# One gate product and one transpose in place of four products, in a gated cross-attention and expert layer

## The edit

TensorE makes one product in step 7 (F in the tokens' columns). VectorE adds the gate to it (`acol`) and keeps F in `gt[1]`; TensorE turns `acol` by a transpose inside `second` of the same step. The scan is as before. `MT` is turned back by TensorE behind the first scores of step 2; VectorE subtracts it from the kept value in step 3, and ScalarE takes the exponential at the end of step 2. The exponential in step 0 is gone, and the table load that it had brought is written there by hand. The log-gate (L863 before) now stands ahead of the scaling of the second sequence in VectorE's step 6.

```diff
 # ScalarE, step 0, behind gelu(u_, NS - 1, True)
-    act.wait_ge(mx_d.sem, mx_d.at(m, 4))
-    act.activation(em[:, :], FM[:, :], ACT.Exp, scale=-1.0).then_inc(em_a.sem, 1)
+    act.preload_act_table_set("natural_log_exp_and_others")
 # ScalarE, step 3
-    act.wait_ge(em_p.sem, em_p.at(m, 1))
-    act.activation(emt[:, :], G[:, 480:512], ACT.Copy).then_inc(em_s.sem, 1)
 # ScalarE, step 2, behind decays(m, ((3, range(8)),))
+    act.wait_ge(em_d.sem, em_d.at(m, 1))
+    act.activation(emt[:, :], emx[:, :], ACT.Exp).then_inc(em_s.sem, 1)
 # VectorE, step 3, ahead of weighted(m, 0)
+    dve.wait_ge(em_p.sem, em_p.at(m, 1))
+    tt(emx[:, :], gt[:, 1, :], G[:, 480:512], ALU.subtract).then_inc(em_d.sem, 1)
 # VectorE, step 7
     dve.wait_ge(lf_p.sem, lf_p.at(p, 1))
+    tt(acol[:, :], G[:, 320:352], gb[:, 0:HB], ALU.add).then_inc(mx_d.sem, 1)
+    dve.tensor_copy(gt[:, 1, :], G[:, 320:352]).then_inc(mx_d.sem, 1)
+    dve.wait_ge(lf_p.sem, lf_p.at(p, 2))
     dve.tensor_copy(aT[:, :], G[0:HB, 64:192]).then_inc(mx_d.sem, 1)
     dve.tensor_tensor_scan(MT[:, :], aT[:, :], aT[:, :], -3.0e38, ALU.max, ALU.max)
-    tt(FM[:, :], G[0:HB, 192:320], MT[:, :], ALU.add).then_inc(mx_d.sem, 1)
-    tt(acol[:, :], G[:, 320:352], gb[:, 0:HB], ALU.add).then_inc(mx_d.sem, 1)
 # VectorE, step 6
-    scaled(m, 1)
     stt(gt[:, 3, :], gb[:, HB:], 0.0, gt[:, 2, :], ALU.min, ALU.subtract).then_inc(lf_d.sem, 1)
+    scaled(m, 1)
     residual(m, 1)
 # TensorE
+def turn(q):
+    pe.wait_ge(mx_d.sem, mx_d.at(q, 2))
+    pe.transpose(G[0:HB, 64:192], acol[:, :], ident[:, :]).then_inc(lf_p.sem, 1)
 def second(n, i, q=None):          # between its products lora2(.., 1, 1) and lora2(.., 0, 1)
+    if q is not None:
+        turn(q)
 # TensorE, step 2, behind scores(m, 0, t)
+    pe.wait_ge(mx_d.sem, mx_d.at(m, 4))
+    pe.transpose(G[:, 480:512], MT[:, :], ident[0:HB, 0:HB]).then_inc(em_p.sem, 1)
 # TensorE, step 3
-    pe.transpose(G[:, 480:512], em[:, :], ident[0:HB, 0:HB]).then_inc(em_p.sem, 1)
 # TensorE, step 7
     pe.wait_ge(lf_d.sem, lf_d.at(p, 1))
-    lf = gt[:, 3, :]
-    mm(G[:, 320:352], ntri[:, :], lf, True, True)
-    mm(G[0:HB, 64:192], gb[:, 0:HB], ident[:, :], True)
-    mm(G[0:HB, 64:192], lf, ntri[:, :], False, True)
-    mm(G[0:HB, 192:320], lf, tri[:, :], True, True).then_inc(lf_p.sem, 1)
+    mm(G[:, 320:352], ntri[:, :], gt[:, 3, :], True, True).then_inc(lf_p.sem, 1)
-    second(t, i - 2)
+    second(t, i - 2, p if i == 7 and ok(p) else None)
 # SyncE, spread_m: the store of MT
-    sp.wait_ge(mx_d.sem, mx_d.at(n, 3))
+    sp.wait_ge(mx_d.sem, mx_d.at(n, 4))
```

More of the change, by code:

```diff
@@ L94, in flamingo_kernel @@
         identh = sb("identh", [P, P], F16)
-        tri = sb("tri", [P, P])
         ntri = sb("ntri", [P, P])
@@ L112, in flamingo_kernel @@
         MT = sb("MT", [HB, P])
-        FM = sb("FM", [HB, P])
-        em = sb("em", [HB, P])
+        emx = sb("emx", [P, HB])
         emt = sb("emt", [P, HB])
@@ L173, in flamingo_kernel @@
         qt_p, qt_h, qt_l = cnt("qt_p", 2), cnt("qt_h", 2), cnt("qt_l", 2)
-        gat_p, gat_s, gat_e, lf_d, lf_p = cnt("gat_p", 1), cnt("gat_s", 2), cnt("gat_e", 2), cnt("lf_d", 1), cnt("lf_p", 1)
+        gat_p, gat_s, gat_e, lf_d, lf_p = cnt("gat_p", 1), cnt("gat_s", 2), cnt("gat_e", 2), cnt("lf_d", 1), cnt("lf_p", 2)
         mx_d = cnt("mx_d", 4)
-        em_a, em_p, em_s = cnt("em_a", 1), cnt("em_p", 1), cnt("em_s", 1)
+        em_d, em_p, em_s = cnt("em_d", 1), cnt("em_p", 1), cnt("em_s", 1)
         dec_a, dec_g = cnt("dec_a", 4), cnt("dec_g", 4)
@@ L348, in body @@
                 if isinstance(t, int) and t == -2:
-                    for tile, v in ((ident, 0.0), (tri, 1.0), (ntri, -1.0), (mhalf, -0.5), (euler, 2.718281828459045)):
+                    for tile, v in ((ident, 0.0), (ntri, -1.0), (mhalf, -0.5), (euler, 2.718281828459045)):
                         pool.memset(tile[:, :], v).then_inc(c_pool.sem, 1)
@@ L354, in body @@
                         pool.memset(rev[:, :, e:e + 1], float(NE - e)).then_inc(c_pool.sem, 1)
-                    pool.wait_ge(c_pool.sem, 7 + NE)
+                    pool.wait_ge(c_pool.sem, 6 + NE)
                     pool.affine_select(out=ident[:, :], in_=ident[:, :], compare_op=ALU.not_equal, fill=1.0, base=0,
                                        pattern=[[-1, P]], channel_multiplier=1).then_inc(c_pool.sem, 1)
[L358 to L361, removed]
+                    pool.affine_select(out=ntri[:, :], in_=ntri[:, :], compare_op=ALU.is_ge, fill=0.0, base=0,
+                                       pattern=[[1, P]], channel_multiplier=-1).then_inc(c_pool.sem, 1)
+                    pool.wait_ge(c_pool.sem, 8 + NE)
                     pool.tensor_copy(identh[:, :], ident[:, :]).then_inc(c_pool.sem, 1)
@@ L496, in body @@
                         if ok(m):
-                            if past(m - 1):
-                                act.wait_ge(em_p.sem, em_p.at(m - 1, 1))
-                            act.wait_ge(mx_d.sem, mx_d.at(m, 4))
-                            act.activation(em[:, :], FM[:, :], ACT.Exp, scale=-1.0).then_inc(em_a.sem, 1)
+                            act.preload_act_table_set("natural_log_exp_and_others")
                         if ok(u_):
@@ L523, in body @@
                         c_high(m, 4)
-                    if i == 3 and ok(m):
-                        act.wait_ge(em_p.sem, em_p.at(m, 1))
-                        if past(m - 1):
-                            act.wait_ge(po_d[1].sem, po_d[1].at(m - 1, 2))
-                        act.activation(emt[:, :], G[:, 480:512], ACT.Copy).then_inc(em_s.sem, 1)
                     if i == 0 and ok(t):
@@ L562, in body @@
                         decays(m, ((3, range(8)),))
+                        act.wait_ge(em_d.sem, em_d.at(m, 1))
+                        if past(m - 1):
+                            act.wait_ge(po_d[1].sem, po_d[1].at(m - 1, 2))
+                        act.activation(emt[:, :], emx[:, :], ACT.Exp).then_inc(em_s.sem, 1)
                     if i == 6 and ok(p):
@@ L767, in body @@
                                 .then_inc(xo_d.sem, 1)
+                    if i == 3 and ok(m):
+                        dve.wait_ge(em_p.sem, em_p.at(m, 1))
+                        if past(m - 1):
+                            dve.wait_ge(em_s.sem, em_s.at(m - 1, 1))
+                        tt(emx[:, :], gt[:, 1, :], G[:, 480:512], ALU.subtract).then_inc(em_d.sem, 1)
                     if i in (3, 4) and ok(m):
@@ L786, in body @@
                         dve.wait_ge(lf_p.sem, lf_p.at(p, 1))
+                        if past(p - 1):
+                            dve.wait_ge(dec_a.sem, dec_a.at(p - 1, 4))
+                        tt(acol[:, :], G[:, 320:352], gb[:, 0:HB], ALU.add).then_inc(mx_d.sem, 1)
+                        dve.tensor_copy(gt[:, 1, :], G[:, 320:352]).then_inc(mx_d.sem, 1)
+                        dve.wait_ge(lf_p.sem, lf_p.at(p, 2))
                         dve.tensor_copy(aT[:, :], G[0:HB, 64:192]).then_inc(mx_d.sem, 1)
-                        dve.wait_ge(mx_d.sem, mx_d.at(p, 1))
+                        dve.wait_ge(mx_d.sem, mx_d.at(p, 3))
                         if past(p - 1):
@@ L792, in body @@
                             .then_inc(mx_d.sem, 1)
-                        dve.wait_ge(mx_d.sem, mx_d.at(p, 2))
-                        if past(p - 1):
-                            dve.wait_ge(em_a.sem, em_a.at(p - 1, 1))
-                        tt(FM[:, :], G[0:HB, 192:320], MT[:, :], ALU.add).then_inc(mx_d.sem, 1)
-                        if past(p - 1):
-                            dve.wait_ge(dec_a.sem, dec_a.at(p - 1, 4))
-                        tt(acol[:, :], G[:, 320:352], gb[:, 0:HB], ALU.add).then_inc(mx_d.sem, 1)
                     if i == 7 and ok(m):
@@ L811, in body @@
                             if isinstance(t, int) and t == 0:
-                                dve.wait_ge(c_pool.sem, 11 + NE)
+                                dve.wait_ge(c_pool.sem, 9 + NE)
                             router(t, False)
@@ L857, in body @@
                                ALU.subtract).then_inc(qt_l.sem, 1)
-                    if i == 6 and ok(m):
-                        scaled(m, 1)
                     if i == 6 and ok(p):
@@ L944, in piece, with second @@
                 return last
-            def second(n, i):
+            def turn(q):
+                pe.wait_ge(mx_d.sem, mx_d.at(q, 2))
+                apart(pe, q, passed)
+                pe.transpose(G[0:HB, 64:192], acol[:, :], ident[:, :]).then_inc(lf_p.sem, 1)
+            def second(n, i, q=None):
                 pe.wait_ge(hi_a.sem, hi_a.at(n, 2 * i + 1))
@@ L970, in body @@
                 if isinstance(t, int) and t == -2:
-                    pe.wait_ge(c_pool.sem, 11 + NE)
+                    pe.wait_ge(c_pool.sem, 9 + NE)
                 if isinstance(t, int) and t == 0:
@@ L985, in body @@
                         last.then_inc(z2_p.sem, 1)
-                    if i == 3 and ok(m):
```

(18 more changed lines are left out.)

## The computation

```python
# _mlstm_forward(q, k, v, ...), per pair of sequences; x is 32 x 128 x 512, 16 heads
log_f = log_sigmoid(fg)
log_f_cum = concatenate([0, cumsum(log_f)])
log_fg = where(tril, log_f_cum[i + 1] - log_f_cum[j + 1], -inf)
log_D = log_fg + ig[j]
max_log_D = max(log_D, axis=-1)
C = (q @ k.T) / sqrt(dh) * exp(log_D - max_log_D)
normalizer = maximum(abs(C.sum(-1)), exp(-max_log_D))
h = (C / (normalizer + 1e-6)) @ v          # then a norm per head
...
x = x + tanh(g_xattn) * mlstm(layernorm(x), ctx, ctx)
x = x + tanh(g_ffn) * ffn(layernorm(x))    # two experts of low rank (LoRA) out of eight, gelu
```

## Baseline

| | before |
|---|---|
| median of 3 runs | 1197.13 us (1196.6 to 1199.78) |
| profiled execution | 1196.63 us, span 1194.9 us |
| TensorE (PE) busy | 1098.6 us, 92% |
| VectorE (DVE) busy | 1011.3 us, 85% |
| ScalarE (ACT) busy | 815.8 us, 68% |
| GpSimd (POOL) busy | 316.0 us, 26% |
| chain that ended last | PE 50%, DVE 28%, issue 10%, ACT 8%, DMA 2% |
| granted TensorE clock | 0.998 of full speed |

### One profiled run, no edit

One profiled execution on the slowest core, in us unless ns is written; L12 is line 12 of the kernel. 1 busy time (PEld: TensorE's weight loads), 2 busy tenths in 40 slices (PEclk: granted clock), 3 DMA queues, 4 the chain that ended last, 5 costly groups with the idle time before them and its releaser, 6 DMA issues.

```text
span 1194.9 us, 33196 instructions
## 1 busy us (share of the span) xinstructions
PE 1098.6 (92%) x12496; PEld 811.8 (68%) x12496; DVE 1011.3 (85%) x2018; ACT 815.8 (68%) x1816; POOL 316.0 (26%) x231
## 2 busy tenths in 40 slices
PE   2239999999999999999999999999999999999997
PEld 1126777777777777777777776767777676767764
DVE  5787988889898988989898898989889898988754
ACT  3658676767768767775867777586777768677442
POOL 2323231412323231232323123232313223221200
PEclk9999999999999999999999999999999999999999
DMA  6832040312104030310303131030303103020000
GB/s 230 302 94 85 19 143 20 113 46 91 50 18 140 18 123 35 105 36 18 140 18 123 35 106 44 17 132 18 123 35 106 53 22 119 0 90 19 1 19 18
DMA packets 42773, 87.41 MB, mean 73 GB/s; under 512 B 6256, under 2 KB 15088, under 8 KB 42096
## 3 DMA queue, kind: packets, MB, share of 16 engines
q1 hardware_dynamic: 42736, 86.91, 21.4%
HBM read 78.25 MB, written 8.65 MB: 73 GB/s over the span
## 4 chain that ended last, share of the span: by engine, by line
PE 50%; DVE 28%; issue 10%; ACT 8%; DMA 2%; POOL 1%; SPq 0%; DVEq 0%; ACTq 0%; POOLq 0%
PE hid L900 23%; PE y L900 16%; PE u_lora L900 4%; PE ring L900 4%; DVE hid L593 3%; DVE hid L595 3%; ACT gv_h L446 2%; ACT hid L424 2%; PE gates_av L900 2%; DVE x L667 2%; DVE uc L659 2%; DVE st L648 2%; DVE qT_l L856 2%; DVE gv_l L605 2%; DVE gv_l L602 2%
## 5 line engine op out<-in xcount | busy, mean ns | idle before, releaser
L900 PE MATMUL hid<-xT_h,w_h 128*128 128x256 f16 x1024 | 280.0, 273 | 2.6 <-ACT hid L424 0.9
L900 PE MATMUL hid<-xT_h,w_l 128*128 128x256 f16 x1024 | 279.6, 273 | 0.0
L900 PE MATMUL hid<-xT_l,w_h 128*128 128x256 f16 x1024 | 279.6, 273 | 0.0
L424 ACT ACTIVATE hid<-hid,b1s 128x256 f32<-128x256 f32 x512 | 205.9, 475 | 65.2 <-DVE gv_l L605 39.6
L900 PE MATMUL y<-w_l,gv_h 128*128 128x512 f16 x512 | 194.0, 379 | 0.0
L900 PE MATMUL y<-w_h,gv_h 128*128 128x512 f16 x512 | 194.0, 379 | 0.0
L900 PE MATMUL u_lora<-a,gv_h 128*128 128x128 f16 x1024 | 150.5, 220 | 11.5 <-DVE xoo L759 6.7
L466 ACT ACTIVATE decay<-decay,acol 128x128 f32<-128x128 f32 x512 | 154.3, 386 | 6.4 <-DMA decay<-mscr 6.2
L444 ACT ACTIVATE gv_h<-hid 128x512 f16<-128x512 f32 x128 | 80.1, 625 | 109.5 <-DVE hid L593 109.4
L900 PE MATMUL y<-w_h,gv_l 128*128 128x512 f16 x512 | 149.2, 380 | 0.0
L404 POOL TENSOR_TENSOR st<-st,mhalf 128x16 f32<-128x16 f32 x32 | 102.4, 3199 | 158.8 <-DVE st L650 158.8
(11 more groups left out here) (187 smaller groups left out, 2426.1 us busy)
## 6 DMA issues: line engine op xcount, KB each, us to landing
decay<-mscr SPq DMA_DIRECT2D x64, 512.0 KB, 5.5
xin<-in_x SPq DMA_DIRECT2D x16, 512.0 KB, 3.4
kin<-in_ctx_T SPq DMA_DIRECT2D x16, 512.0 KB, 8.7
vin<-in_ctx_tok SPq DMA_DIRECT2D x16, 512.0 KB, 3.4
xres<-in_x SPq DMA_DIRECT2D x16, 512.0 KB, 8.0
out<-xoo SPq DMA_DIRECT2D x16, 512.0 KB, 2.8
hid<-in_w1t SPq DMA_DIRECT2D x2, 1024.0 KB, 10.0
xoo<-in_w2t SPq DMA_DIRECT2D x2, 1024.0 KB, 10.1
```

The source lines that it names most:

```text
L424: act.activation(hid[:, int(second), i % 2, k * T:(k + 1) * T], H[i % 2][:, k * T:(k + 1) * T], ACT.Gelu_apprx_tanh, bias=b1s[:, 2 * i + k ...
L900: return pe.matmul(out_, l, r, start=start, stop=stop, skip_group_check=True)
```

## Forecast, written ahead of the run

TensorE, busy 68.14 of 69.4 us a pair, was taken to bound the kernel in most steps, but VectorE and GpSimd in step 7. Sixteen pairs, 16 x (0.1 - 0.17) = -1 us, gave 1196.3 us, between 1190.5 and 1200.5 us.

## On the chip

The edit saved 0.75% of the run time.

The changed kernel takes 1188.81 us (median of 6 runs, 1187.18 to 1190.23) against 1197.2 us for the kernel before in the same session (1196.6 to 1199.78). The ratio is 0.9925 with a 95% interval of 0.9913 to 0.9937: the change makes the kernel 0.75% faster, 8.4 us. The forecast was no measurable difference, 1196.3 us, and a range whose low end was 1190.5 us.

A forecast was written before the change was run, and what follows sets the result against it.

The forecast's parts named there:

- The transpose: Maxima's transpose in TensorE-bound step 3: costs 0.17 us there; behind step 2's first scores it falls into a 0.37 us wait.
- Step 7, the chain said to grow by 0.1 us: VectorE and GpSimd chain to the normalization: the log-gate ahead of the scaling L659 lengthens it by about 0.1 us.
- The saved products: TensorE, step 7: near 0.9 us a pair saved, but it becomes a longer wait for ScalarE's cast L446.
- The way to the other side: Step 7: late transpose holds VectorE's scan beyond 635.4, normalization 0.4 us a pair later, about 1202 us; chance of slower 0.20.
- The exponential and the table load: ScalarE, step 0: the 0.31 us exponential goes, but later casts end in slack; the preload stands where the table load was.

## Review

### Why the prediction was wrong, and where it was right

**The main cause.** More than half of the gain in a period is the transpose of the running maxima, taken out of a stretch in which TensorE sets the time. Moved alone in the kernel before, from step 3 to behind the first scores of step 2, it made the kernel 3.4 us faster (1193.38 against 1196.79 us, ratio 0.9968, interval 0.9957 to 0.998) and the period 0.26 us shorter, of 0.50 us that the whole change takes off it (69.30 to 68.80). The rest of the period is 0.11 us in step 7 and 0.10 to 0.12 us at the end of step 4. Over the loop these make 6.4 of the 7.5 us by which the profiled span fell; 1.1 us lie in the start and the end and aren't explained.

**Where the sum failed.** The prediction added 0.1 us for step 7 and took off 0.17 us for the transpose, 0.07 us a pair or 1 us in all (from 1197.13 us this gives 1196.0 or 1196.1, where it states 1196.3). The period measured fell by 0.50 us. The largest error is the term for step 7, which had the wrong sign (0.21 us); then comes a pause of 0.1 us at the end of step 4, which the sum did not have; then the transpose, taken for too little by 0.09 us.

**The transpose: right mechanism, wrong size.** The prediction said that the transpose would fall into a wait of TensorE for VectorE in step 2, and put 0.17 us on it, its length in the chain. This term of the sum was mis-sized: moved alone, the transpose brought 0.26 us. The neighbours of the transpose, both products with 128 rows of weights, start 0.38 us apart around it instead of 0.11, so its price is 0.27 us: its weights have 32 rows, and it stands 0.20 and 0.18 us from its neighbours. The scores of step 2 have 32 rows too; behind them, the distance to the next full product grows from 0.15 to 0.18 us only. The price of the change of form is paid there already: float16 scores of 32 rows, without the transpose, stand about 0.1 us further than usual from the products of 128 rows ahead of them and behind them. The Trainium skill, "TensorEngine Tiling (Array Packing)", section "Key Properties", says that a change of the tiling mode drains TensorE; the trace agrees, with 0.27 us against 0.03 us, though it doesn't show the drain as such. The chain gave the transpose its share between two others, 0.17 us, which was less than what the stretch lost by it.

**Step 7, the chain said to grow by 0.1 us: wrong sign.** The prediction saw that the chain there runs over VectorE and GpSimd to the normalization, and that the log-gate ahead of the scaling adds 0.1 us to it. It does: GpSimd's addition of the epsilon starts 0.10 us later. What the prediction missed is that the same addition gets 0.22 us shorter (0.44 to 0.22 us in the loop), because VectorE's scan of the maxima moved away from it: the net is 0.11 us gained. Before, scan and addition began together and ended 0.02 us apart. With one more scan put into VectorE's idle time behind the kept gate, the addition took 0.32 us, again ended 0.02 us behind the scan, and the normalization started 0.10 us later. The Trainium skill, "SBUF — State Buffer", section "Who interferes with whom", says that a VectorE instruction with two SBUF inputs contends with a GpSimd instruction that reads SBUF, and calls the port pair that they share an exclusive lock. The scan has two inputs in SBUF (it reads the same tile twice), and the two ends 0.02 us apart agree with this; which port was held is not in the trace.

**The saved products: right.** The prediction said that what TensorE saves in step 7 becomes a longer wait for ScalarE's cast. With three products of the old shapes put back behind the transpose, 0.77 us of TensorE's time, the kernel took 1189.53 us (after: 1188.81, with overlapping ranges) and the period stayed at 68.79 us, while TensorE's wait of 0.61 us for the first cast vanished. The products were put back behind the transpose; ahead of it, where they would also delay it, they weren't tried.

**The way to the other side: real, and avoided by the new order.** The prediction feared that the late transpose holds the scan and so the normalization. In the kernel after, the scan and GpSimd's power end 0.02 us apart (629.85 and 629.83), as forecast, and the normalization follows them. With the log-gate put back behind the scaling the transpose came later, VectorE waited 0.97 us for it instead of 0.45, the normalization started 0.34 us later, and the kernel took 1192.39 us. The operation priced by the prediction as a loss of 0.1 us is what keeps the late transpose from holding the normalization.

**A pause that the prediction's sum did not have.** At the end of step 4 VectorE's subtraction L605 started 0.21 to 0.22 us after ScalarE's cast had ended, in twelve of the loop's thirteen passes, 0.47 us in the first pass, and 0.10 us in the three bodies written out beside the loop (one ahead of it, two behind); in the kernel after it is 0.10 us everywhere. Nothing that the change touches stands between the two. One small operation more in VectorE's step 3 of the kernel before, its result unused, brought it to 0.10 us everywhere and the kernel to 1195.27 us against 1198.5 (ratio 0.9979, interval 0.997 to 0.9989); VectorE came to step 4's last operations at the same time as without it. The change too adds an operation there. That an added operation takes the pause away is shown; that the pause hangs on the place of an instruction in the loop's program is the nearest reading, and what makes it is open. In the later passes it is no transfer of instructions: the kernel before has none on its instruction queues between 212.7 and 1057 us, which covers them all (in the first pass there were some, one of them ending at 200.6 us, as the longer pause began). The Trainium skill, "Runtime: NRT & Kernel Launch", section "Instruction fetch mechanics", says that a taken branch to a page that isn't loaded forces a DMA fetch of that page; these passes show no such fetch.

**The exponential and the table load: right.** The prediction gave nothing for the exponential that goes from ScalarE's step 0. The casts there came 0.2 us earlier (the first starts as the table load ends), and the period shows no gain: from the normalization to VectorE's read of Y in step 2 the lead stays at 0.11 us.

### What to carry to other kernels

A small product of another row count is priced by the distance of its neighbours, not by its own length; put it beside products of its own form, ahead of a wait. A wait of one engine is worth looking at for what runs on the others in that time: here an idle VectorE halved a GpSimd operation on the chain. And where a gain of a tenth of a microsecond a pass has no cause in the work, add an unused operation ahead of it and see whether it goes, before a story is told about it.

### What had not been expected of the hardware

A scan of 32 x 128 float32 values with both inputs in SBUF lengthened a GpSimd addition of two elements a partition from 0.22 to 0.44 us, and in both cases seen GpSimd ended 0.02 us behind the scan. A float32 transpose with 32 rows of weights cost 0.27 us between products of 128 rows and 0.03 us behind products of 32. In a program loop one instruction of VectorE started 0.11 us later than it could, 0.37 us in the loop's first pass, until one unused operation stood ahead of it.
